# Layer-start rows put off, weights' low halves split into per-unit pieces, and the scan layer's first front moved into the units before it

## The diff under test

In both feed-forward layers the statistics, norms, transposes and queries of the second and fourth block leave units 0 to 5 and are issued in units 6 to 14 of block 0. In the first layer GpSimd subtracts the weights' low halves in pieces of one unit, `LO_AT`, ahead of the unit that needs them, and the weights land in other memory. The scan layer's first front is issued in the units of the last two blocks of the first layer, in other PSUM banks; its factors for tiles 0 to 7 come earlier and those for 8 to 15 in the first scan pair. The first layer's loop over blocks is unrolled, and the second layer's loop starts at block 1.

```diff
+        staged = nc.alloc_sbuf_tensor_at("staged", [P, WORK["workr"]], fp32, offset=base)
+        W_at = after_routing - GT * NEXP
+        end = WORK["work"] - KD * NEXP - EC * DM
+        assert end >= used["ffn", "work"]
+        stage = {"wq": work[:, W_at:W_at + KD * P],
+                 "wg": staged[:, hT_words:hT_words + KD * INTER],
+                 "wu": staged[:, 3 * hT_words:3 * hT_words + KD * INTER],
+                 "wd": staged[:, 4 * hT_words + 2 * NEXP:4 * hT_words + 2 * NEXP + FC * DM],
+                 "de": work[:, end:end + KD * NEXP],
+                 "ue": work[:, end + KD * NEXP:end + KD * NEXP + EC * DM]}
...
-        SPLITS = [("wq", wq, "v"), ("wu", wu, "p"), ("wg", wg, "p"), ("wd", wd, "p"), ("de", de, "p"), ("ue", ue, "p")]
-        SPLITS_A = [("win", win, "v"), ("wz", wz, "v"), ("wdt", wdt, "v")]
+        SPLITS = [("wq", wq, "v"), ("wg", wg, "p"), ("wu", wu, "p"), ("wd", wd, "p"), ("de", de, "p"), ("ue", ue, "p")]
+        LO_AT = {0: (("wg", 0), ("wu", 0), ("wg", 1), ("wu", 1), ("wg", 2), ("wu", 2), ("wd", 0)),
+                 1: (("wg", 3), ("wu", 3), ("wd", 1)), 2: (("wg", 4), ("wu", 4), ("wd", 2)),
+                 3: (("wg", 5), ("wu", 5), ("wd", 3)), 4: (("wg", 6), ("wu", 6), ("wd", 4)),
+                 5: (("wg", 7), ("wu", 7), ("wd", 5)), 6: (("wd", 6), ("wd", 7), ("de", 0)),
+                 7: (("de", 1), ("ue", 0)), 8: (("de", 2), ("ue", 1)), 9: (("de", 3), ("ue", 2)), 10: (("ue", 3),)}
+        LO_DONE = {piece: n + 1 for n, piece in enumerate(itertools.chain(*LO_AT.values()))}
+        SPLITS_A = [("win", win, "v"), ("wdt", wdt, "v"), ("wz", wz, "v")]
...
+        def wait_lo(eng, *pieces):
+            eng.wait_ge(w_lo["p"], max(LO_DONE[piece] for piece in pieces))
...
-                     "most": list(range(12)), "last": list(range(12, 16))}
+                     "most": list(range(8)), "last": list(range(8, 16))}
...
+            def front_early(u):
+                if u < NU:
+                    for _ in range(3):
+                        most()
+                if u == START + 2:
+                    split_lo(dve, v, "v", SPLITS_A[:2], len(SPLITS))
+                elif u == NU:
+                    while most.n < most.count:
+                        most()
+                    ch.wait()
+                    normalized(0, xn_a, AG, att_s["xn"])
+                elif u == NU + 3:
+                    lo_of(0, 0, True)
+                elif u == NU + 4:
+                    raw_dt(0, True)
+            def front_late(u):
+                if u == START:
+                    conv(0, 0, 0, sizes0)
+                elif u == START + 1:
+                    conv(0, 0, 1, sizes0)
                 elif u == START + 2:
-                    split_lo(dve, v, "v", SPLITS_A[1:], len(SPLITS) + 1)
-                for _ in range(3):
-                    most()
-                if u == NU - 1:
-                    wait_split(dve, SPLITS + SPLITS_A)
-                    ch.wait()
-                    normalized(0, xn_a, AG, att_s["xn"])
+                    split_lo(dve, v, "v", SPLITS_A[2:], len(SPLITS) + 2)
+                    conv(0, 0, 2, sizes0)
+                elif u == START + 3:
+                    conv(0, 0, 3, sizes0)
+                    while sizes0.n < sizes0.count:
+                        sizes0()
+                    ch.wait(sizes0.last)
+                    step_sizes(0, 0)
+                elif u == START + 4:
+                    conv(0, 0, 4)
+                else:
+                    dve.wait_ge(att_s["hps"], nth(1))
+                    normalized(AG, xn_a, AG, att_s["xn"])
...
                 transposed_lo(S, 1)
-                if L == 0:
-                    for n in (2, 3):
-                        first_sums(n)
-                factors("odd")
-                if L == 0:
-                    wait_split(dve, SPLITS[:3])
                 step(0, 0, S)
-                for n in (2, 3):
-                    dve.wait_ge(S["hps"], nth((n - 1) * KD))
-                    normalized(NORDER[n] * GT, xn[:, n % 2, :, :], GT, S["xn"])
                 step(1, 0, S)
                 routing(0, S, 0)
                 routing(0, S, 1)
                 step(2, 0, S)
                 routing(0, S, 2)
-                transposed_lo(S, 2)
                 step(3, 0, S)
                 routing(0, S, 3)
                 routing(0, S, 4)
                 step(4, 0, S)
                 routing(0, S, 5)
-                transposed_lo(S, 3)
                 routing(0, S, 6)
                 routing(0, S, 7)
                 step(5, 0, S)
                 routing(0, S, 8)
                 routing(0, S, 9)
+                odd = Steps(factor, FACTOR, "odd")
+                def later(u):
+                    if u == START and L == 0:
+                        first_sums(2)
+                        first_sums(3)
+                        ch.wait()
+                    elif u == START + 1:
+                        for _ in range(8):
+                            odd()
+                    elif u == START + 2:
+                        while odd.n < odd.count:
+                            odd()
+                        ch.wait()
+                        normalized(NORDER[2] * GT, xn[:, 0, :, :], GT, S["xn"])
+                    elif u == START + 4:
+                        transposed_lo(S, 2)
+                    elif u == START + 5:
+                        normalized(NORDER[3] * GT, xn[:, 1, :, :], GT, S["xn"])
+                    elif u == START + 7:
+                        transposed_lo(S, 3)
+                ffn_block(0, S, True, L, later)
                 if L == 0:
-                    wait_split(dve, SPLITS)
-                with dve.Fori(0, BLOCKS - 1) as i:
-                    ch.enter(i, ROUTE + (GT if L == 0 else 0))
-                    ffn_block(i, S, True, L)
-                    ch.leave(BLOCKS - 1)
-                ffn_block(BLOCKS - 1, S, False, L)
-            ffn(0)
+                    ffn_block(1, S, True, L)
+                    ffn_block(BLOCKS - 2, S, True, L, front_early)
+                    ffn_block(BLOCKS - 1, S, False, L, front_late)
...
+                norm = Steps(variance, RSQRT + 1, r) if prev else Steps(factor, FACTOR, "last")
...
+            most = Steps(factor, FACTOR, "most")
+            sizes0 = Steps(softplus, SOFTPLUS, 0, 0)
+            ffn(0)
             FRONT = CONVC * (TAPS - 2) + SOFTPLUS
             PREV = 1 + RSQRT + 1 + AG
-            lo_of(0, 0)
-            raw_dt(0)
-            sizes = Steps(softplus, SOFTPLUS, 0, 0)
-            conv(0, 0, 0, sizes)
-            conv(0, 0, 1, sizes)
-            while sizes.n < sizes.count:
-                sizes()
-            ch.wait(sizes.last)
-            step_sizes(0, 0)
-            conv(0, 0, 2)
-            last_factors = Steps(factor, FACTOR, "last")
-            rest_of_front(0, 0, last_factors)
-            while last_factors.n < FACTOR:
-                last_factors()
...
+            def front_early(u):
+                if u == START:
+                    act.wait_ge(ffn_s[0]["pps"], nth((BLOCKS - 2) * EC))
+                    split_hi(SPLITS_A[:2])
+                elif u == NU + 3:
+                    hi_of(0, 0, True)
+                elif u == NU + 5:
+                    sizes(0)
+                    conv_in(0, 0, 0, True)
+            def front_late(u):
+                if u == START:
+                    act.wait_ge(ffn_s[0]["pps"], nth((BLOCKS - 1) * EC))
+                    split_hi(SPLITS_A[2:])
+                    conv_in(0, 0, 1, True)
+                elif u == START + 1:
+                    conv_silu(0, 0, 0)
+                    conv_in(0, 0, 2, True)
+                elif u == START + 2:
+                    conv_silu(0, 0, 1)
+                    conv_in(0, 0, 3, True)
+                elif u == START + 3:
+                    conv_silu(0, 0, 2)
+                    conv_in(0, 0, 4, True)
+                elif u == START + 4:
+                    conv_silu(0, 0, 3)
+                else:
+                    conv_silu(0, 0, 4)
+                    gate(1, 0, True)
...
+            def weights_lo(pieces):
+                where = {name: (n + 1, t) for n, (name, t, _) in enumerate(SPLITS)}
+                for name, n in pieces:
+                    number, t = where[name]
+                    pool.wait_ge(w_hi, number)
+                    full_lo, full_hi = t[:, LO], t[:, HI].bitcast(fp32)
+                    whole = stage[name].rearrange("p (a b) -> p a b", b=t.shape[3])
+                    at = (slice(None), slice(None), slice(P * n, P * (n + 1))) if name in ("wg", "wu", "de") else (slice(None), n)
+                    gp.tensor_tensor(full_lo[at], whole[at], full_hi[at], ALU.subtract).then_inc(w_lo["p"], 1)
+            def ffn_block(i, S, more, first=False, fresh=False):
                 for u in range(NU):
                     if u:
                         lo(u - 1, i, S)
-                    if u in late:
```

(167 more changed lines are left out.)

141 lines of the change are left out of this document (65 added, 76 removed).

## The computation

```python
    x = x + 0.5 * _L0_ffn_ref(_layernorm(x, axis=-1), ...)
    x = x + _L0_attn_ref(_layernorm(x, axis=-1), ...)
    x = x + 0.5 * _L0_ffn_ref(_layernorm(x, axis=-1), ...)
...
    # feed-forward: x is (2048, 256); gate_w, up_w (256, 1024); 512 experts
    queries = (hidden_states @ W_q).reshape(2, n, RETRIEVAL // 2)
    routing = jnp.einsum('tnd,tdk->tnk', queries, keys)
    scores2, idx2 = jax.lax.top_k(routing, TOP_K)
    ...
    ew = jax.nn.silu(ew) * jax.nn.softmax(scores, axis=-1)
    experts_states = jnp.einsum('nk,nkh->nh', ew, ue).reshape(b, s, h)
    mlp = jax.nn.silu(x @ gate_w) * (x @ up_w) @ down_w
    return mlp.reshape(b, s, h) + experts_states
...
    # scan layer
    zxbcdt = u @ W_in.T
    conv = conv_b
    for k in range(D_CONV):
        conv = conv + conv_w[:, k] * xpad[:, k:k + L, :]
    xBC = jax.nn.silu(conv)
    dt = jax.nn.softplus(dt + dt_bias)
    y = ssd_scan(x * dt[..., None], A * dt, B_ssm, C_ssm, block_len=CHUNK)
    y = rmsnorm_grouped(y * jax.nn.silu(z), norm_w, NGROUPS)
    return y @ W_out.T
```

## Where the time went without the edit

| | |
|---|---|
| median of 3 runs | 757.29 us (755.0 to 758.22) |
| profiled execution, its own time | 755.69 us |
| its span | 753.9 us |
| granted TensorE clock, mean | 0.967 |
| TensorE matmul busy | 667.7 us (89%) |
| VectorE busy | 575.7 us (76%) |
| ScalarE busy | 324.3 us (43%) |
| GpSimd busy | 292.6 us (39%) |

### One profiled run, no edit

One profiled execution on the slowest core, in us unless ns is written; L12 is line 12 of the kernel. 1 busy time (PEld: TensorE's weight loads), 2 busy tenths in 40 slices (PEclk: granted clock), 3 DMA queues, 4 the chain that ended last, 5 costly groups with the idle time before them and its releaser, 6 DMA issues.

```text
span 753.9 us, 12064 instructions
## 1 busy us (share of the span) xinstructions
PE 667.7 (89%) x3728; PEld 538.8 (71%) x3728; DVE 575.7 (76%) x1424; ACT 324.3 (43%) x670; POOL 292.6 (39%) x208
## 2 busy tenths in 40 slices
PE   0678999999999689889898989889798999999996
PEld 0566888888888557666675757565687888888886
DVE  4999896795977757687877769675889995876941
ACT  3454423415242545464645465463353524324232
POOL 5255363543634232323324232323025452732632
PEclk9999999999999779999999999998999999999999
DMA  9101000000000000000000000000000000000000
GB/s 340 50 1 64 1 0 1 0 0 0 0 0 1 0 1 1 1 1 1 1 0 0 0 0 0 0 0 0 1 1 0 2 29 0 0 28 0 28 1 29
DMA packets 6273, 11.02 MB, mean 15 GB/s; under 512 B 736, under 2 KB 5088, under 8 KB 5856
## 3 DMA queue, kind: packets, MB, share of 16 engines
q1 hardware_dynamic: 6240, 10.62, 3.9%
HBM read 8.52 MB, written 2.10 MB: 14 GB/s over the span
## 4 chain that ended last, share of the span: by engine, by line
issue 31%; PE 30%; DVE 19%; POOL 14%; ACT 3%; SPq 1%; DVEq 1%; POOLq 0%; ACTq 0%
PE bank L1259 19%; PE bank L1357 7%; POOL workr L1154 6%; PE bank L1265 2%; POOL workr L1158 2%; POOL adiag L1213 2%; DVE work L720 2%; POOL work L1166 2%; POOL work L1221 1%; DVE work L440 1%; DVE rs L395 1%; PE bank L1486 1%; DVE work L558 1%; DVE equal L534 1%; POOL work L1225 1%
## 5 line engine op out<-in xcount | busy, mean ns | idle before, releaser
L1154 POOL TENSOR_TENSOR workr<-work,workr 128x512 fp32r<-128x512 f32 x64 | 89.7, 1401 | 167.2 <-ACT workr L903 167.2
L1259 PE MATMUL bank<-workr,wg 128*128 (+1 forms) x384 | 103.9, 406 | 1.5 <-DVE work L558 1.5
L1357 PEld LDWEIGHTS bank<-wd,workr 128*128 128x128 f32 x768 | 99.4, 191 | 8.0 <-DVE x L599 3.1
L1357 PE MATMUL bank<-wd,workr 128*128 128x256 f32 x768 | 103.3, 284 | 0.5
L903 ACT ACTIVATE workr<-work 128x512 fp32r<-128x512 f32 x64 | 40.4, 631 | 141.1 <-DVE work L558 122.1
L1259 PE MATMUL bank<-workr,wu 128*128 (+1 forms) x384 | 98.5, 392 | 0.0
L720 DVE SCALAR_TENSOR_TENSOR work<-work,small 128x256 f32<-128x256 f32 x120 | 82.2, 685 | 17.8 <-ACT hist L1026 16.3
L1265 PE MATMUL bank<-cst,work 128*128 128x128 f32 (+1 forms) x400 | 64.1, 284 | 35.5 <-DVE work L440 25.2
L1265 PEld LDWEIGHTS bank<-cst,work 128*128 128x128 f32 (+1 forms) x400 | 47.7, 146 | 65.0 <-issue 45.1
L1259 PE MATMUL bank<-workr 128*128 128x256 f32 (+2 forms) x432 | 77.7, 327 | 7.9 <-DVE workr L730 5.9
L1259 PEld LDWEIGHTS bank<-workr,wu 128*128 128x128 f32 x384 | 72.8, 190 | 15.8
(11 more groups left out here) (148 smaller groups left out, 1178.6 us busy)
## 6 DMA issues: line engine op xcount, KB each, us to landing
x<-in_u SPq DMA_DIRECT2D x4, 512.0 KB, 6.8
out<-x SPq DMA_DIRECT2D x4, 512.0 KB, 2.9
work<-in_wu SPq DMA_DIRECT2D x1, 1024.0 KB, 5.9
work<-in_wg SPq DMA_DIRECT2D x1, 1024.0 KB, 7.9
work<-in_wd SPq DMA_DIRECT2D x1, 1024.0 KB, 11.7
work<-in_win SPq DMA_DIRECT2D x1, 640.0 KB, 4.1
work<-in_de SPq DMA_DIRECT2D x1, 512.0 KB, 10.6
work<-in_ue SPq DMA_DIRECT2D x1, 512.0 KB, 11.3
```

What stands on the lines that cost most here:

```text
L1154: gp.tensor_tensor(gus[:, LO, n % 2, :], gu[:, n % 2, :], gus[:, HI, n % 2, :].bitcast(fp32), ALU.subtract)\
L1259: last = nc.tensor.matmul(out, lhsT, rhs, start=n == 0, stop=n == len(pairs) - 1)
L1357: last = nc.tensor.matmul(o, lhsT, rhs, start=u % NU == 0 and m == 0 and g % 2 == 0, stop=u == NU - 1 and m == 2, skip_group_check=True)
```

## Forecast, written ahead of the run

The prediction took TensorE to bound steady blocks and VectorE the first layer's start and, after the change, block 0; 757 - 3 - 3 - 9 = 742 us, range 727 to 757.

## On the chip

New time over old: 1.038, so slower.

The changed kernel takes 787.07 us (median of 4 runs, 782.96 to 797.04) against 757.75 us before: a ratio of 1.038, 95% interval 1.0335 to 1.0427. It is slower by 3.8%; the forecast was 742 us. The ratios leave out runs in the slow state, which are over 1.5% above the fastest of their kernel: here the one of 797.04 us, without which the median is 783.82 us, and further down two of six, without which 776.36 us becomes 774.27 us.

The account below looks back on a forecast made before the run.

Parts of the forecast that it names:

- VectorE as the limit at the first layer's start: First layer's start: VectorE's statistics (2.63 us) and reciprocal root (4.61 us) stand in the chain ahead of the first unit.
- clearing about 11 us there: First layer's start: statistics, reciprocal root, norms and low halves go out of the way, about 11 us or more.
- perhaps 8 us of slack there: Units 6 to 14 of block 0: VectorE, busy 18.40 of 20 us at first, has perhaps 8 us of slack in all.
- a gain of 3 us: First layer's block 0: VectorE becomes the limit as the work comes back, so 3 us are gained, not 11.
- The strongest way to the other side: Blocks 0, 2 and 3: unready transposes and projections stall units on TensorE and ScalarE; about 762 us; slower had chance 0.11.
- the three gains: 3 us at the first layer's start, 3 us at the second layer's start, 9 us at the scan's first front.
- 9 were to be saved: First layer's end: of about 27 us of front alone, 13 us lengthen units and 5 us stay behind, saving 9 us.
- The last layer was to start in the same way and gain 3 us: Second feed-forward layer's start: VectorE busy 19.73 of 20 us, as in the first layer; 3 us gained.

## Afterwards

### Why the prediction was wrong

The main cause: the rows of two blocks were put off from units 0 to 5, where VectorE would otherwise wait, into units 6 to 14, where it had, in the first layer, 8.3 us to spare for 13.4 us of work and TensorE's queue then waited for the rows. That costs 13.8 us in the first layer and 12.1 us in the last, 25.9 of the 28.1 us by which the profiled executions differ. Putting off alone, added to the kernel before, took 785.96 us, as slow as the whole change (787.07); with the last layer's rows put back, the lag behind the kernel before changed by -0.6 us over the start of that layer, not by +12.1.

- The prediction had VectorE as the limit at the first layer's start, and taking the work away as clearing about 11 us there. This step failed first. Of the 11 us, 4.4 were not work (see the last section). The rest stood in the chain of waits, but right beside another chain. With it gone and nothing else changed, unit 0 came at 40.13 and not 40.89 us: ScalarE's high halves of the weights end at 38.05 us and its table load and activation follow. What a chain shows is what ended last; before, ScalarE's activation for unit 0 had ended at 38.89 us, only 2.0 us ahead of that product, and it starts 1.1 us later in this kernel, so 0.8 us were won. The 5.1 us that the full change gains at unit 0 (40.89 to 35.81) come with the change to the weights and not with putting off: ScalarE no longer makes two of these halves (1.04 us each) ahead of that unit, and with the statistics, factors and norms back in place the unit still starts at 35.97 us.
- It then let the work come back in units 6 to 14, set perhaps 8 us of slack there against the 11, and counted a gain of 3 us. The direction of the load was right, the sum was not. The 8 us (8.3 by the trace) were idle time of VectorE spread over the whole stretch, while the put-off work falls into units 6 to 13, and most of it has to be ready for block 1 at unit 12. From the product of unit 6 to that of block 1's last MLP unit the stretch grew from 49.25 us (79.78 to 129.03) to 68.89 (73.90 to 142.79), by 19.6 us, more than the 13.4 us that VectorE spends there on the moved work (statistics 2.7, factors 4.4, norms 3.7, low halves 2.6). Slack that comes after the deadline, and in pieces behind waits, can't be counted.
- The strongest way to the other side, that rows not ready stall whole units in TensorE's order, is what came, but the price was mis-sized: the prediction had it take back the three gains (762 us), and it cost 26 us. TensorE waits 8.57 us at the transposes for the norms, and while it waits no unit behind it runs, so ScalarE and VectorE idle too (VectorE 3.48 us at the next expert unit). Moving these transposes one unit later gave 778.21 us; making the norms early with TensorE's order as it was gave 770.46 us. So the rows' lateness is the cause, and the order a part of its price, some 11 us of lag in the two layers.
- Of the 27 us in which the scan's first front stood alone, 9 were to be saved. The term came to nothing. In the kernel with only the front spread the first product that reads the scan's state starts 0.85 us earlier (267.02 against 267.87; the prediction's row at 271.70 is a product behind it, here 0.45 us earlier), and the first diagonal product of the second 256-token group 4.7 us earlier (311.39 against 316.10). In the last blocks TensorE waits 6.38 us in unit 15 for the low half of the front's rows, which VectorE makes behind two parts of `routing` and a unit's product, and 2.66 us for a block's residual, which stands behind the front's norms on VectorE: about the 9 us. Then the scan gave back more than had been gained: two returns of its loop cost about 7 us each with the front spread alone (from one group's first diagonal product to the next group's it is 40.5 us across a return, not 33.2), and the kernel took 764.67 us, ratio 1.013. In the full change the groups across the returns grow by 5.2 and 4.2 us, and other groups are shorter, so the whole middle of the kernel is 2.2 us later. Why the returns grew is not shown.
- The last layer was to start in the same way and gain 3 us. It lost 12.1 us by the same cause. There no weights are split, which rules GpSimd's pieces out as the reason.

### What to carry to other kernels

Before work is moved away from a stretch, look at what its engine would do there instead: if the next wait ends only a little earlier, the time was free, and any place where the engine is busy is worse. When work is put off in an in-order queue, price it at its deadline: what the producer can finish before that, not the idle time of the whole stage. And a consumer that stands in the queue ahead of ready work turns one engine's lateness into everyone's.

### What the runs showed of the hardware

Ahead of the first unit the prediction counted a reciprocal square root of 4.61 us as VectorE's work; nearly all of it was a wait. VectorE's row (start us, us), and GpSimd's of the same time, both before:

```profile
35.17 4.60 DVE L395 SCALAR_TENSOR_TENSOR rs<-rs 128x8 f32<-128x8 f32 x1
```

```profile
35.16 4.59 POOL L314 TENSOR_TENSOR wd<-work,wd 128x2048 fp32r<-128x2048 f32 x1 [14.05 <-ACT wd L1004]
```

The same operation takes 0.17 us beside it; it was held for exactly as long as GpSimd's whole-tensor subtraction. The Trainium skill, "SBUF — State Buffer", section "SBUF: two separate sides", says that VectorE and GpSimd share a port pair by an exclusive lock, kept for the whole instruction; this trace agrees. In the changed kernel GpSimd subtracts in pieces of about 0.75 us: beside two of them, of 0.72 us, the same kind of step takes 0.65 us (87.68 and 88.36 us) and not 4.60.

At a return of the scan's loop VectorE waited 0.59 us in front of its first instruction before, and 5.15 us with the front spread alone, with no releaser in the profile; every kernel with the spread front shows such a wait of 3 us or more at the same instruction, and neither the kernel before nor putting off alone does (0.55 to 0.62 us). The Trainium skill, "Runtime: NRT & Kernel Launch", section "Instruction fetch mechanics", says that a taken branch whose target lies outside the instruction pages held must wait for a fetch. That would fit a loop that the longer code before it has moved against those pages, but no run here moved the code alone, so the cause stays open. The queues that bring in instructions carried 33 packets before, 39 with putting off alone and 52 with the front spread alone; that fits too, but the code had grown as well.

After a long wait TensorE's products are slow. Two stretches of the changed kernel (stretch, its length, busy us of TensorE, its weight loads, VectorE, ScalarE and GpSimd with counts, granted clock, DMA share, GB/s):

```profile
66.00:72.00 6.00, 5.94 (x21) 4.89 (x22) 5.90 (x5) 1.60 (x3) 4.60 (x4) 0.61 0.01 3
72.00:78.00 6.00, 3.98 (x27) 3.18 (x26) 5.86 (x20) 1.12 (x2) 2.67 (x3) 1.00 0.00 0
```

Behind 6.41 us of waiting the granted clock is 0.61, that is, the lower of its two levels (1.2 GHz) for most of these 6 us, and then 1.00 again, the upper (2.4 GHz). One MLP unit's gate projection, six matmuls, took 2.93 us there and 1.55 at 111.57 us. So part of the price of a wait is paid in the products behind it.
